# Moving three late Q projections ahead of the FFN's first tile, in an attention and FFN kernel on eight cores

## The chip, the cores and the metric

One Trainium2 chip. The same program runs on 8 of its cores, each on one batch element of its own, and the cores exchange nothing. The metric is the device time in microseconds (us) of the slowest core. The abbreviations are the profile's: PE is the TensorE matmul, PEld its weight load, DVE is VectorE, ACT is ScalarE, POOL is GpSimd, SP is SyncE.

## What is computed

```python
# x: (8, 2048, 1024) float32; 16 heads of 64
xq = rope(x @ wq_w.T + wq_b); xk = rope(x @ wk_w.T + wk_b); xv = x @ wv_w.T + wv_b
attn = softmax(xq @ xk.T / sqrt(64)) @ xv           # per head
x1 = layernorm(x + attn)                            # over the 1024 columns, no scale or shift
w8 = quantize_e4m3(ffn_weight); x8 = quantize_e4m3(x1)
out = layernorm(x1 + x8 @ w8.T + ffn_bias)
```

## The kernel before

**Steps.** The attention of one core is cut into 64 blocks: a pair of heads p (8 pairs) by 256 queries c (8 of them). A block takes eight half steps, one for every 256 keys; two half steps make one step m, so that there are 256 steps, four to a block. In a half step PE makes the scores of the block's queries against 256 keys (four matmuls into a slot of `ps_sc`, L576), ACT takes the exponential of the 128x1024 tile into `PT` (L684), and PE multiplies `PT` with the values (16 matmuls of two half steps in a step, `ps_pv`, L597). ACT runs 512 of these exponentials one behind the other, and each waits for its scores.

**One accumulator.** All blocks but two use the same bank `ps_pv`. When a block ends, at a step that is a multiple of four, DVE runs `norm` (L829, L831, L835): reciprocal, product, addition into the residual `xr`. PE's first value matmul of the next block waits until L831 has read the bank.

**Fills.** The remaining matmuls are cut into jobs that fill PE's time between the attention's matmuls: K, Q and V projections and the halves of the FFN's tiles (F). Each job is written by hand or by a planner into two steps, half of it in each (four matmuls of 128x512, L518 for K and Q, L538 for F). A job uses the one bank `ps_j`: the next can't start until DVE has emptied it. For a Q job DVE adds the bias (L753) and then applies the rotary embedding in four operations (L803 to L818). In an even step the fill comes behind the value matmuls on PE, in an odd step ahead of them. The planner's part ends with step 163. From step 164 the lists `F_AT` and `_late` (L138, L139) say by hand where a job starts: F tile t takes the four steps from `F_AT[t]`, and a Q job two. Steps without a fill are called bare here.

**An FFN tile** of 128 rows (t of 16) goes through: BN1, the statistics of `xr` (two bn_stats and an aggregate on DVE, L860 to L863); RS1, a logarithm and an exponential on ACT (L644, L648) for two tiles together; YQ, the quantization to fp8 on DVE (L872); T, eight transposing matmuls at step `F_AT[t] - 1` into the slot of `ps_sc` that the next scores would take (L553), emptied half by ACT (L676) and half by DVE (`yqT`, L792), with the next step's scores waiting for both; the two F jobs, each with an evacuation on DVE into `zf` (L775); the bias, added by a DMA of POOL; BN2, RS2 and OUT, the same statistics on `zf` and the scaling (L916), and then a store by SP. Tiles 14 and 15 come after the last step. A part of their statistics is taken in quarters earlier (`QUARTER_AT`, L880).

**Order on an engine.** Every engine runs its queue in order. Within a step DVE's queue is: the T evacuation, job evacuations, YQ, OUT, norm, rope, BN1, quarters, BN2. On ACT it is: the first exponential, the T evacuation, the logarithms, the second exponential, the roots.

Of the kernel before, what the change touches and what calls it, by code (L numbers as in the profile page):

```python
# [134 lines left out]


T_AT = {}
F_AT = (170, 174, 178, 182, 196, 200, 204, 208, 222, 226, 232, 236, 248, 252)  # L138
_late = [(186, 4, 2), (188, 5, 2), (190, 6, 2), (192, 7, 2), (212, 4, 3), (214, 5, 3), (216, 6, 3), (218, 7, 3)]  # L139
for _t, _m in enumerate(F_AT):  # L140
    while _late and _late[0][0] < _m:
        _m0, _p, _c = _late.pop(0)
# [21 lines left out]
def at(table, m, what):  # L164
    table.setdefault(m, []).append(what)

for _t, (_bn, _rs, _yq) in enumerate(((164, 167, 167), (165, 167, 172), (166, 170, 176), (167, 170, 180),
                                      (178, 185, 186), (183, 185, 196), (195, 199, 202), (197, 199, 204),  # L170
                                      (209, 212, 214), (210, 212, 224), (226, 229, 230), (227, 229, 234),
                                      (241, 244, 245), (242, 244, 248))):
    at(BN1, _bn, _t)
    at(YQ, _yq, _t)
    if _t % 2 == 0:
        at(RS1, _rs, len(GROUPS))
        GROUPS.append((_t, _t + 1))
for _t, (_bn, _rs, _out) in enumerate(((179, 182, 184), (182, 184, 186), (185, 188, 190), (201, 203, 204),
                                       (205, 207, 208), (211, 213, 218), (221, 223, 224), (223, 225, 228),
                                       (233, 235, 236), (237, 239, 240), (243, 245, 248), (245, 248, 252))):  # L180
    at(BN2, _bn, _t)
    at(RS2, _rs, _t)
    at(OUT, _out, _t)
GROUPS += [(14,), (15,)]
GROUP_OF = {t: gi for gi, ts in enumerate(GROUPS) for t in ts}
QUARTER_AT = {168: (14, 0), 170: (14, 1), 171: (15, 0), 172: (15, 1)}

EVAC = {}
for _j in range(len(JOBS)):
# [67 lines left out]
def build_nc():  # L257
# [72 lines left out]
    with ExitStack() as ctx:  # L330
# [408 lines left out]
        def _(e):  # L739
# [119 lines left out]
            def bn_tile(src, slot, done, count):  # L859
                e.bn_stats(bn[:, slot, 0:6], src[:, 0:512]).then_inc(done, 1)  # L860
                e.bn_stats(bn[:, slot, 6:12], src[:, 512:1024]).then_inc(done, 1)  # L861
                e.wait_ge(done, count + 2)
                e.bn_aggr(mv[:, slot, :], bn[:, slot, :]).then_inc(done, 1)  # L863
# [11 lines left out]
            def quarter(t, q):  # L875
                if q == 2:
                    e.wait_ge(nrm, NRM_DONE[BLOCK_OF[5, 7]])
                elif q < 2:
                    e.wait_ge(nrm, NRM_DONE[BLOCK_OF[3, 7]])
                return e.bn_stats(bnq[:, t - TAIL, 6 * q:6 * q + 6], xr[:, t, q * 256:(q + 1) * 256])  # L880
# [21 lines left out]
            for m in range(-1, NPER):  # L902
# [31 lines left out]
                for i in BN1.get(m, ()):  # L934
# [3 lines left out]
                    bn_tile(xr[:, i, :], i % 4, bn1, 3 * i)  # L938
                if m in QUARTER_AT:
                    quarter(*QUARTER_AT[m]).then_inc(bn_q, 1)  # L940
                for i in BN2.get(m, ()):
# [83 lines left out]
```

## Time and profile before

| | us |
|---|---|
| median of 3 runs | 601.3 (601.22 to 602.3) |
| the profiled execution | 601.16 |
| its span, slowest core (6) | 599.6 |
| spans of its eight cores | 596.2 to 599.6 |

Busy shares of the slowest core's span: PE 93%, ACT 87%, DVE 63%, PEld 60%, POOL 6%. The 1.56 us between the profiled time and the span lie outside of the first and last instruction. A timeline row gives a start, a length, an engine, a line of the kernel, an operation, and how many instructions in a row were merged; in brackets stands the idle time of the engine before it with what ended it. A row of stretches gives the busy time of PE, PEld, DVE, ACT and POOL, then PEclk, the granted share of TensorE's full 2.4 GHz clock (0.50 is the lower level, 1.2 GHz).

### The profile page before, as it was taken

How to read it: one execution, taken by the hardware profiler on the slowest of the kernel's cores; microseconds unless marked ns; L12 is line 12 of the kernel's file. 1: busy time of each engine (PE TensorE's matmuls, PEld its weight loads, DVE VectorE, ACT ScalarE, POOL GpSimd, SP SyncE). 2: the span in 40 equal slices, each digit the busy share in tenths (PEclk: the TensorE clock that was granted, in tenths of full speed). 3: DMA queues.
4: the chain of work that ended last, by engine and by line, in shares of the span. 5: the costliest groups of instructions: out<-in, count | busy, mean ns of one | idle time of the engine just before them, and what ended most of it. 6: DMA issues, size and time to landing. Idle time of an engine off the chain costs nothing.

```text
span 599.6 us, 22131 instructions; the slowest of 8 cores (596.2 to 599.6 us)
## 1 busy us (share of the span) xinstructions
PE 557.8 (93%) x8122; PEld 359.1 (60%) x8122; DVE 380.2 (63%) x892; ACT 519.5 (87%) x596; POOL 36.9 (6%) x64
## 2 busy tenths in 40 slices
PE   7688999999999999999999999799999998897964
PEld 3455567577567667677666775455555655554631
DVE  0333756666766666678667776746876676666466
ACT  1377899999999999999999999889999998999944
POOL 9001000001000000001000000001001000100000
PEclk9999999999999999999999999899999998999888
DMA  7999914002201300402200000023402620532253
GB/s 125 171 251 276 282 45 90 3 3 41 51 3 20 73 3 5 88 21 54 37 21 20 20 3 3 1 38 58 120 38 37 143 37 37 130 84 74 107 106 142
DMA packets 14023, 42.88 MB, mean 72 GB/s; under 512 B 1952, under 2 KB 2080, under 8 KB 12896
## 3 DMA queue, kind: packets, MB, share of 16 engines
q0 software_dynamic: 8304, 28.05, 23.3%
q1 hardware_dynamic: 5616, 13.41, 6.8%
q8 instruction: 70, 1.15, 0.8%
q14 instruction: 33, 0.27, 0.1%
HBM read 43.56 MB, written 8.39 MB: 87 GB/s over the span
## 4 chain that ended last, share of the span: by engine, by line
PE 81%; DVE 7%; issue 5%; ACT 4%; DMA 2%; DVEq 0%; ACTq 0%; POOL 0%; POOLq 0%
PE ps_sc L576 21%; PE ps_pv L597 20%; PE ps_j L518 18%; PE ps_j L528 10%; PE ps_j L538 8%; ACT PT L684 3%; DMA xT<-xTc 2%; PE ps_sc L553 1%; DVE bn L860 1%; DVE bn L861 1%; DVE yq L872 1%; PE ps_sc L597 1%; DVE on_s L831 0%; DVE t L806 0%; DVE zf L783 0%
## 5 line engine op out<-in xcount | busy, mean ns | idle before, releaser
L684 ACT ACTIVATE PT<-ps_sc 128x1024 bf16<-128x1024 f32 x512 | 497.0, 1023 | 39.8 <-PE ps_sc L576 25.4
L597 PEld LDWEIGHTS ps_pv<-va,PT 128*128 128x128 bf16 x3968 | 147.0, 98 | 56.1 <-issue 40.2
L597 PE MATMUL ps_pv<-va,PT 128*128 128x65 bf16 x3968 | 169.6, 195 | 4.8 <-DVE on_s L831 2.5
L576 PE MATMUL ps_sc<-qT,kT 64*128 64x256 bf16 x2048 | 161.4, 274 | 11.5 <-ACT PT L684 5.1
L576 PEld LDWEIGHTS ps_sc<-qT,kT 64*128 64x128 bf16 x2048 | 79.2, 94 | 71.7 <-issue 55.7
L528 PE MATMUL ps_j<-wv,xT 128*128 128x128 bf16 x1024 | 67.2, 219 | 1.8 <-ACT raw L667 1.1
L518 PE MATMUL ps_j<-xT,wq 128*128 128x512 bf16 x248 | 63.4, 379 | 1.8 <-ACT raw L667 1.4
L518 PE MATMUL ps_j<-xT,wk 128*128 128x512 bf16 x248 | 63.4, 380 | 0.2
L528 PEld LDWEIGHTS ps_j<-wv,xT 128*128 128x128 bf16 x1024 | 57.7, 98 | 8.8 <-issue 8.2
L538 PE MATMUL ps_j<-wfq,yqT 128*128 128x512 bf16 x232 | 61.1, 387 | 0.1
L803 DVE TENSOR_TENSOR t<-raw,tab_s 128x512 bf16<-128x512 bf16 (+1 forms) x66 | 27.6, 417 | 50.6 <-ACT raw L667 36.5
L775 DVE SCALAR_TENSOR_TENSOR zf<-xr,rstd,ps_j 128x512 f32<-128x512 f32 x28 | 20.9, 747 | 34.3 <-PE ps_j L538 34.2
L765 DVE TENSOR_TENSOR va<-ps_j,bv_s 128x512 bf16<-128x512 f32 x32 | 22.2, 694 | 30.6 <-PE ps_j L528 18.4
L835 DVE TENSOR_TENSOR xr<-xr,on_s 128x256 f32<-128x256 f32 x64 | 27.2, 425 | 11.4 <-DVE on_s L831 11.4
L518 PEld LDWEIGHTS ps_j<-xT,wq 128*128 128x128 bf16 x248 | 19.8, 97 | 24.2 <-issue 8.3
L518 PEld LDWEIGHTS ps_j<-xT,wk 128*128 128x128 bf16 x248 | 19.8, 97 | 22.0 <-issue 6.3
L753 DVE TENSOR_SCALAR raw<-ps_j,bq_s 128x512 bf16<-128x512 f32 x28 | 21.0, 750 | 16.0 <-PE ps_j L518 16.0
L538 PEld LDWEIGHTS ps_j<-wfq,yqT 128*128 128x128 bf16 x232 | 19.1, 99 | 19.3 <-issue 5.1
L831 DVE TENSOR_TENSOR on_s<-ps_pv,rc_s 128x256 f32<-128x256 f32 x62 | 26.4, 425 | 6.5
L753 DVE TENSOR_SCALAR raw<-ps_j,bk_s 128x512 bf16<-128x512 f32 x28 | 21.0, 750 | 14.3 <-PE ps_j L518 14.3
L806 DVE STREAM_SHUFFLE t<-t 128x256 f32<-128x256 f32 (+1 forms) x66 | 28.6, 434 | 1.0 <-issue 0.4
L479 POOL DMA_DIRECT2D zf<-bfrep x14 | 12.2, 874 | 257.0 <-DVE zf L775 257.0
(73 smaller groups left out, 330.3 us busy)
## 6 DMA issues: line engine op xcount, KB each, us to landing
xr<-x POOLq DMA_DIRECT2D x8, 1024.0 KB, 48.8
zf<-bfrep POOLq DMA_DIRECT2D x16, 512.0 KB, 5.9
out<-zf SPq DMA_DIRECT2D x15, 512.0 KB, 3.0
xT<-xTc POOLq DMA_DIRECT2D x8, 512.0 KB, 22.5
wst<-wfh SPq DMA_DIRECT2D x16, 256.0 KB, 2.7
wk<-wkg POOLq DMA_DIRECT2D x8, 256.0 KB, 4.2
wq<-wqg POOLq DMA_DIRECT2D x8, 256.0 KB, 6.2
wv<-wvg POOLq DMA_DIRECT2D x8, 256.0 KB, 4.9
```

What stands on the lines that cost most here:

```text
L518: i = e.matmul(ps, w[:, cc, :], xT[:, 2 * c:2 * c + 2, cc, :], start=(cc == 0), stop=(cc == NC - 1))
L528: i = e.matmul(ps[:, k * 128:(k + 1) * 128], xT[:, 2 * v + k // 2, cc, (k % 2) * 128:(k % 2 + 1) * 128], wv[:, p % 2, cc, :], start=(m == ...
L538: i = e.matmul(ps, yqT[:, t % 2, cc, :], wfq[:, cc, c2 * 512:(c2 + 1) * 512], start=(cc == 0), stop=(cc == NC - 1))
L576: i = e.matmul(ps_sc[:, slot(n), half * 512 + k * 256:half * 512 + k * 256 + 256], kT[r0:r0 + 64, p % 4, kt * 128:(kt + 1) * 128], qT[r0:r ...
L597: i = e.matmul(acc_of(b)[:, a:a + 65], PT[:, n % 4, half * 512 + k * 256 + t * 128:half * 512 + k * 256 + (t + 1) * 128], va[:, p % 4, kt, ...
L684: e.activation(PT[:, n % 4, :], ps_sc[:, slot(n), :], AF.Exp, bias=SHIFT, scale=0.125).then_inc(exp_done, 1)
L753: e.tensor_scalar_add(raw[:, u % 2, :], ps, bias_s[:, p:p + 1]).then_inc(dve_out, 1)
L765: e.tensor_add(dst, ps.rearrange("p (t h d) -> p t h d", t=4, d=64), bv.to_broadcast([128, 4, 2, 64])).then_inc(dve_out, 1)
L803: e.tensor_mul(t1[:, 0:w], raw[:, u % 2, 0:w], tab[:, c, 0, at0:at0 + w]).then_inc(rope, 1)
L806: e.stream_shuffle(t3[:, 0:w].bitcast(F32), t2[:, 0:w].bitcast(F32), mask=SWAP).then_inc(rope, 1)
L831: e.tensor_mul(on, acc[:, :, :, 0:64], rc.to_broadcast([128, 2, 2, 64])).then_inc(nrm, 1)
L835: e.tensor_add(xsl, xsl, on).then_inc(nrm, 1)
```

## The change

Only the hand-written tables change; the work done is the same. The jobs Q(4,2), Q(5,2) and Q(6,2) go from steps 186, 188 and 190 to 164, 166 and 168, and Q(7,2) from 192 to 188. The F tiles 0 to 3 start at 172, 176, 180 and 184 where they started at 170, 174, 178 and 182. (The four steps that the title of the change speaks of are half steps: two of the steps as counted here.) Before, the bare steps were 164 to 169, 194 and 195; after, they are 170, 171 and 190 to 195. The transposes of tiles 0 to 3 go from 169, 173, 177, 181 to 171, 175, 179, 183. Statistics, quantization and output of tiles 0 to 5 are moved with them, and the four quarters go from 168 to 172 to 190 to 193.

```diff
-F_AT = (170, 174, 178, 182, 196, 200, 204, 208, 222, 226, 232, 236, 248, 252)
-_late = [(186, 4, 2), (188, 5, 2), (190, 6, 2), (192, 7, 2), (212, 4, 3), (214, 5, 3), (216, 6, 3), (218, 7, 3)]
+F_AT = (172, 176, 180, 184, 196, 200, 204, 208, 222, 226, 232, 236, 248, 252)
+_late = [(164, 4, 2), (166, 5, 2), (168, 6, 2), (188, 7, 2), (212, 4, 3), (214, 5, 3), (216, 6, 3), (218, 7, 3)]
...
-for _t, (_bn, _rs, _yq) in enumerate(((164, 167, 167), (165, 167, 172), (166, 170, 176), (167, 170, 180),
-                                      (178, 185, 186), (183, 185, 196), (195, 199, 202), (197, 199, 204),
+for _t, (_bn, _rs, _yq) in enumerate(((162, 168, 169), (166, 168, 174), (171, 175, 178), (173, 175, 182),
+                                      (178, 187, 190), (185, 187, 194), (195, 199, 202), (197, 199, 204),
...
-for _t, (_bn, _rs, _out) in enumerate(((179, 182, 184), (182, 184, 186), (185, 188, 190), (201, 203, 204),
+for _t, (_bn, _rs, _out) in enumerate(((181, 184, 186), (184, 186, 188), (187, 189, 190), (201, 203, 204),
...
-QUARTER_AT = {168: (14, 0), 170: (14, 1), 171: (15, 0), 172: (15, 1)}
+QUARTER_AT = {190: (14, 0), 191: (14, 1), 192: (15, 0), 193: (15, 1)}
```

## Rows read from the trace of the kernel before

**Rows 1.** Spans and granted clock of two of the eight cores.

```profile
core 1: 596.2 us, clock 0.989
...
core 6: 599.6 us, clock 0.980
```

**Rows 2.** The page's chain that ended last, and its costliest group.

```profile
PE 81%; DVE 7%; issue 5%; ACT 4%; DMA 2%; DVEq 0%; ACTq 0%; POOL 0%; POOLq 0%
...
L684 ACT ACTIVATE PT<-ps_sc 128x1024 bf16<-128x1024 f32 x512 | 497.0, 1023 | 39.8 <-PE ps_sc L576 25.4
```

**Rows 3.** Timeline of ACT, core 6, around steps 157 to 172.

```profile
360.09 17.90 ACT L684 ACTIVATE PT<-ps_sc 128x1024 bf16<-128x1024 f32 x18 [0.39 <-PE ps_sc L576]
...
374.22 3.77 ACT L684 ACTIVATE PT<-ps_sc 128x1024 bf16<-128x1024 f32 x4
...
388.46 1.02 ACT L684 ACTIVATE PT<-ps_sc 128x1024 bf16<-128x1024 f32 x1 [1.46 <-PE ps_sc L576]
```

**Rows 4.** Timeline of PE, core 6: value matmuls of steps 163 and 165, scores of 170.

```profile
373.07 0.67 PE L597 MATMUL ps_pv<-va,PT 128*128 128x65 bf16 x16
...
377.11 0.87 PE L597 MATMUL ps_pv<-va,PT 128*128 128x65 bf16 x16 [1.33 <-DVE on_s L831]
...
387.70 1.03 PE L576 MATMUL ps_sc<-qT,kT 64*128 64x256 bf16 x8 [0.97 <-DVE yqT L792]
```

**Rows 5.** Timeline of DVE, core 6: a Q job, norm, BN1 and the T0 evacuation.

```profile
373.41 0.75 DVE L753 TENSOR_SCALAR raw<-ps_j,bq_s 128x512 bf16<-128x512 f32 x1 [1.10 <-PE ps_j L518]
...
376.26 0.18 DVE L829 RECIPROCAL rc_s<-ps_pv 128x4 f32<-128x4 f32 x1
...
377.48 0.69 DVE L860 BATCH_NORM_STATS2 bn<-xr 128x6 f32<-128x512 f32 x1
...
378.99 0.67 DVE L860 BATCH_NORM_STATS2 bn<-xr 128x6 f32<-128x512 f32 x1
...
386.78 0.67 DVE L792 CAST yqT<-ps_sc 128x512 bf16<-128x512 f32 x1
```

**Rows 6.** Busy time and granted clock of stretches, core 6.

```profile
377.60:380.80 3.20, 3.20 (x39) 1.97 (x36) 2.99 (x7) 2.49 (x4) 0.00 (x0) 0.50 0.02 5
...
387.60:391.00 3.40, 3.30 (x28) 1.81 (x28) 0.18 (x1) 2.12 (x4) 0.00 (x0) 0.50 0.00 0
```

**Rows 7.** Timeline of ACT, core 1: starts of steps 164, 170 and 196.

```profile
374.36 3.77 ACT L684 ACTIVATE PT<-ps_sc 128x1024 bf16<-128x1024 f32 x4
...
387.83 1.02 ACT L684 ACTIVATE PT<-ps_sc 128x1024 bf16<-128x1024 f32 x1 [1.25 <-PE ps_sc L576]
...
442.85 3.06 ACT L684 ACTIVATE PT<-ps_sc 128x1024 bf16<-128x1024 f32 x3
```

**Rows 8.** Timeline of ACT, core 6: steps 194 to 212.

```profile
440.37 2.85 ACT L684 ACTIVATE PT<-ps_sc 128x1024 bf16<-128x1024 f32 x3
...
444.77 6.00 ACT L684 ACTIVATE PT<-ps_sc 128x1024 bf16<-128x1024 f32 x6
...
460.95 0.60 ACT L676 ACTIVATE yqT<-ps_sc 128x512 bf16<-128x512 f32 x1 [0.30 <-PE ps_sc L553]
...
479.47 1.02 ACT L684 ACTIVATE PT<-ps_sc 128x1024 bf16<-128x1024 f32 x1
```

**Rows 9.** Timeline of ACT, core 6: bare steps from 240 on.

```profile
541.36 8.36 ACT L684 ACTIVATE PT<-ps_sc 128x1024 bf16<-128x1024 f32 x9
...
549.61 1.11 ACT L684 ACTIVATE PT<-ps_sc 128x1024 bf16<-128x1024 f32 x1
```

**Rows 10.** Granted clock in two later stretches, core 6.

```profile
500.20:503.60 3.40, 3.40 (x30) 1.60 (x28) 0.99 (x3) 1.94 (x2) 0.00 (x0) 0.51 0.02 5
...
554.80:558.20 3.40, 3.28 (x41) 2.66 (x42) 2.14 (x3) 2.94 (x4) 0.00 (x0) 0.51 0.02 5
```

**Rows 11.** Granted clock of steps 164 to 170, core 1.

```profile
374.30:389.80 15.50, 10.72 (x184) 6.75 (x180) 11.23 (x28) 13.94 (x19) 0.00 (x0) 1.00 0.00 1
```

**Rows 12.** Granted clock in the bare steps from 240 on, core 7.

```profile
541.30:554.40 13.10, 10.38 (x172) 6.04 (x168) 9.44 (x21) 13.10 (x20) 0.86 (x1) 1.00 0.34 83
```

## The prediction

> **What bounds the kernel now.** I read the spans of the cores first. They lie from 596.2 us (core 1) to 599.6 us (core 6) [rows 1], although all run the same program, so 3 us depend on something that is not the same on every core. The page then names PE as 81% of the chain that ended last, and ACT's 512 exponentials as the costliest group, with 497.0 us busy and 39.8 us idle before them [rows 2]. Both are close to full, so I take the exponentials as the kernel's clock hand: every step is two of them, and the time is the sum of the steps.
>
> Two rates come out of the timeline of ACT. From step 157 to step 164 every step has a fill, and seven steps take 374.22 - 360.09 = 14.13 us, 2.02 us each: PE sets that, as its matmuls follow each other with no gap there. In bare steps nine exponentials take 549.61 - 541.36 = 8.25 us, 0.917 each, so a step is 1.83 us and ACT sets it [rows 3, 9]. The number of bare steps between 164 and 196 is eight before and eight after, so the two rates alone give no change. Only stalls can.
>
> The stalls of the stretch from step 164 to step 196 are these. On core 6 it lasts 444.77 - 374.22 = 70.55 us, on core 1 442.85 - 374.36 = 68.49 us [rows 3, 7, 8]. At step 165 PE idles 1.33 us on L831, because DVE came to norm late, behind a Q job; in step 170 PE's scores wait 0.97 us for T0's evacuation on DVE, which stood behind norm and a quarter and started only at 386.78 us [rows 4, 5]. ACT idles 1.46 us from that [rows 3]. Behind both places core 6's clock is granted at 0.50, for 3.2 us and 3.4 us, with PE busy throughout [rows 6]. Core 1 has the waits, 1.25 us of ACT's idling at step 170, and its clock stays at 1.00 [rows 7, 11]. The difference of the two cores in this stretch, 70.55 - 68.49 = 2.06 us for two falls, prices one fall in a thin stretch at about 1.0 us.
>
> **The change part by part.** I rebuild the stretch from step 164 to step 196 from rows where the same pattern already runs.
>
> Steps 164 to 169 with three Q jobs: 6 x 2.02 = 12.1 us, and what DVE adds. A Q job holds DVE from 373.41 to 376.26, 2.85 us; norm 1.22 us (to 377.48); one BN1 1.51 us (to 378.99) [rows 5]. Four steps with two jobs, one norm and one BN1 need 5.70 + 1.22 + 1.51 = 8.43 us of DVE, and four filled steps last 8.07 us: DVE is over-full by 0.36 us. BN1 of tile 0 goes to step 162, so the job of 163 would be taken 0.35 us later than at 373.41, and norm starts at 376.61 instead of 376.26. In the trace PE's value matmuls start 0.85 us behind the start of norm (377.11 against 376.26) [rows 4, 5], so at 377.46. With a fill in step 165 PE comes to them two filled steps behind 373.07, at 377.10 [rows 4]. The wait is about 0.35 us, and it is paid in full, since filled steps have no slack. The same repeats at 168 and 169 behind BN1 of tile 1: 0.7 us together. Its bounds are 0 (if the job evacuations overlap more tightly) and 1.4 us (each twice as late). The emptying of `ps_j` itself is hidden: a job ends 2 us before the next starts, and 0.75 us of L753 with 0.7 us of lateness still fits. If that cover went, each late 0.1 us would be PE's. Subtotal 12.8 us.
>
> Steps 170 and 171, bare, with T0 at the end: the same form as 194 and 195 with T4, 444.77 - 440.37 = 4.40 us [rows 8]. T0 now stands three steps behind a norm, where before it stood one behind it. That is the main gain: the wait for DVE and what follows it fall away. What is late next is DVE itself. Carrying the reckoning on, the job of 165 is taken at 377.83, BN1 of tile 1 ends at 382.19, the job of 167 and norm at 386.26, and the job of 169, with a YQ of some 0.7 us between its evacuation and its rope, at 389.8. Step 171 starts at 374.2 + 12.8 + 1.8 = 388.8, and T's evacuation follows about 0.8 us behind the start, at 389.6. The two meet within 0.2 us, and this is the thinnest margin in the sum; I add nothing for it.
>
> Steps 172 to 187, the F tiles 0 to 3 with T1 to T3: before, steps 196 to 211 hold the same sequence, 479.47 - 444.77 = 34.70 us [rows 8]. There, one of three transposes (T6) found its quantized tile 0.5 us late, because a BN stood two steps ahead of it and YQ one step ahead; ACT idled 0.30 us and DVE's half was late [rows 8]. After the change T1 and T3 stand like this (BN1 of tile 3 in 173 and YQ in 174; BN2 of tile 0 in 181 and YQ in 182). One more such delay than in the model row: 34.7 + 0.5 = 35.2 us, bounds 34.7 and 35.7.
>
> Steps 188 and 189 with Q(7,2): 2 x 2.02 = 4.0 us. Steps 190 to 194, bare: 5 x 1.83 = 9.2 us. The norm in 192 finds DVE free: the job of 189, YQ, OUT and quarters are done some 0.1 us before it. Step 195 with T4 as before: 4.40 - 1.83 = 2.6 us [rows 8, 9]. Logarithms and roots on ACT cost 0.2 us a pair in bare steps, hardly anything in filled ones; all of RS1 and RS2 here now stand in filled steps.
>
> The rest is hidden. The four quarters are in bare steps, where DVE has room. The DMAs of POOL (bias of tiles 0 to 3) and SP's stores of tiles 0 and 1 are two steps later, with the same distance of four to six steps to their readers, since BN2 and OUT move with them; store 2 stays at 190, and tile 4's evacuation, at 197, waits only for store 0 (step 186). Q jobs at 164 to 168 overwrite query slots last read at steps 135 to 151, so they wait for nothing. If any of these covers were gone it would cost at most the wait of one step.
>
> Sum: 12.8 + 4.4 + 35.2 + 4.0 + 9.2 + 2.6 = 68.2 us. Against core 6's 70.55 that is -2.35 us, against core 1's 68.49 only -0.3 us. Core 6 then has a span of 597.2 us, with its two later falls of the clock left in place [rows 10]. The other cores start below it and also lose what falls they have in steps 165 to 172; the lowest, core 1, has none and would end at 596.2 - 0.3 = 595.9 us, so core 6 stays the slowest but for chance. The profiled execution was 601.16 us, so 598.8 us; the median of the runs is 0.14 us above it: **598.9 us**.
>
> **The clock.** On core 6 the granted clock fell behind a stretch in which PE paused for 1.33 us, and in the bare steps from 240 on only at 554.8 us, at their end; on core 7 it stayed at 1.00 there [rows 4, 6, 10, 12]. So I take it that what counts is a bare stretch with a stall in it. The change trades six bare steps with two stalls for six with none and a T at the end. I take no fall at 171 (T4 behind two bare steps cost 4.40 us, with nothing left over for one [rows 8]) and one on some core at 190 to 196, which is hidden in the maximum as long as that core isn't the slowest.
>
> The Trainium skill speaks against this. Its page "TensorE: Matmul & The Clock Gate", section "A second HAM failure mode: psum-queue depth-cycling", describes a kernel whose TensorE idles briefly between groups of matmuls often enough that its clock swings between the two levels, and it pays for each return. By that rule six bare steps in a row would be thin enough wherever they stand.
>
> **The rivals.** (B) The falls move with the gap. Then steps 190 to 197 have on nearly every core what 164 to 171 have now. For it: core 6's fall at 554.8 us in just such a row of bare steps. Against it: core 7, without one there [rows 12]. Price: 1.0 us for each of two falls, so 68.2 + 2.0 = 70.2 us on the slowest core, 600.9 us.
>
> (C) Slower: DVE's queue stays over-full up to T0. Place: step 171, where `yqT` L792 stands behind the job of 169, YQ and rope. From the point where it starts over 0.5 us behind the end of the transposes, the scores of step 172 wait for it, as those of step 170 did: 1.46 us of ACT's idling, a fall of the clock behind that with 1.0 us, and the 1.4 us bound of steps 164 to 169 in place of 0.7. Together 68.2 + 1.46 + 1.0 + 0.7 = 71.4 us, and with one fall in the new gap 72.4 us: 603.1 us. Against it: DVE catches up in step 170, which has no job.
>
> (D) More than forecast: DVE's lateness costs nothing, and the falls at 500.2 and 554.8 us don't happen on the slowest core, as they hang on a chance that differs by core [rows 10]. Price: 0.7 us of DVE's term and, of two falls at 1.0 us, about one, as the end then goes to another core: 598.8 - 1.7 = 597.1 us.
>
> (E) The change only shifts the same bare steps and the undisturbed step sum is all there is: core 1's -0.3 us on every core, 601.0 us. That holds if the falls happen at new places with the same total, and so it shares its mark with B.
>
> **How the numbers follow.** The forecast case (598.1 to 600.1 us, from the bounds of the DVE term, 0 to 1.4, and of T1 and T3) has 0.50; D 0.20; B with E 0.22; C 0.08. The range for 8 in 10 reaches from 597.4 to 601.2 us, over most of B and part of D. A measurement of this kernel can tell 0.2%, 1.2 us, from no change: below 600.1 us is faster, above 602.5 us slower. The forecast and D are faster, and a little of B: 0.72. Most of B and E is the same: 0.21. C: 0.07.
>
> **What would show it.** In the profile after: T0's evacuation on DVE starts right behind the transposes and no wait of the scores on L792 near 391 us; value matmuls at 165 and 169 waiting 0.3 to 0.4 us on L831; about 3.0 us for steps 175 and 183 and 2.5 for 179; bare steps 190 to 194 at 1.83 us; granted clock 1.00 from 374 to 392 us on all cores; the stretch from step 164 to 196 at 68.2 us, with cores closer together. Wrong would be a granted clock of 0.50 at 430 to 446 us on several cores (B), or DVE late at step 171 (C).

## The result and the profile after

The changed kernel takes 598.15 us (median of 4 runs, 598.13 to 598.5) against 601.26 us of the kernel before on the same occasions. The ratio is 0.9951 with a 95% interval of 0.9937 to 0.9965: faster by 3.1 us, where 2.4 us were forecast. Executions in which the cores of one die showed a lower clock and a longer time than the others are left out of every ratio and median here. The profiled execution took 598.13 us. Spans of its cores:

```profile
core 1: 596.6 us, clock 0.988
core 2: 593.4 us, clock 0.991
core 3: 595.6 us, clock 0.991
...
core 6: 594.0 us, clock 0.991
core 7: 596.5 us, clock 0.989
```

Core 6, the slowest before, is now among the fast ones, and cores 1 and 7 stand out. On the page of the slowest core, the idle time ahead of the exponentials (L684) went from 39.8 us [rows 2] to 36.5, and ahead of the value matmuls (L597) from 4.8 us to 3.0; the busy times hardly moved. Before, then after:

```profile
L597 PE MATMUL ps_pv<-va,PT 128*128 128x65 bf16 x3968 | 169.6, 195 | 4.8 <-DVE on_s L831 2.5
```

```profile
L684 ACT ACTIVATE PT<-ps_sc 128x1024 bf16<-128x1024 f32 x512 | 496.6, 1025 | 36.5 <-PE ps_sc L576 22.2
...
L597 PE MATMUL ps_pv<-va,PT 128*128 128x65 bf16 x3968 | 168.5, 194 | 3.0 <-ACT PT L684 1.6
```

The timeline of ACT, core 6 (start, length, what, idle before), answers to [rows 3, 8]. The rows at 373.35, 386.21, 390.45, 425.51, 429.63 and 441.20 begin with steps 164, 170, 172, 188, 190 and 196.

```profile
373.35 1.94 ACT L684 ACTIVATE PT<-ps_sc 128x1024 bf16<-128x1024 f32 x2
...
386.21 2.85 ACT L684 ACTIVATE PT<-ps_sc 128x1024 bf16<-128x1024 f32 x3 [0.18 <-PE ps_sc L576]
389.05 0.60 ACT L676 ACTIVATE yqT<-ps_sc 128x512 bf16<-128x512 f32 x1
...
390.45 1.95 ACT L684 ACTIVATE PT<-ps_sc 128x1024 bf16<-128x1024 f32 x2
...
425.51 1.94 ACT L684 ACTIVATE PT<-ps_sc 128x1024 bf16<-128x1024 f32 x2
...
429.63 10.19 ACT L684 ACTIVATE PT<-ps_sc 128x1024 bf16<-128x1024 f32 x11
...
441.20 1.03 ACT L684 ACTIVATE PT<-ps_sc 128x1024 bf16<-128x1024 f32 x1
```

T0's evacuation at 389.05 has no wait behind it any more: the 1.46 us of ACT's idling at step 170 are gone. The stretch from step 164 to step 196 takes 441.20 - 373.35 = 67.85 us in place of 70.55 us. On core 1 it is 442.19 - 374.19 = 68.00 us, against 68.49 us before, when core 1 was the one core without a fall of the clock, that is without a time at 0.50 of it, there [rows 7, 11]:

```profile
374.19 1.94 ACT L684 ACTIVATE PT<-ps_sc 128x1024 bf16<-128x1024 f32 x2
...
442.19 1.94 ACT L684 ACTIVATE PT<-ps_sc 128x1024 bf16<-128x1024 f32 x2
```

The stretches of core 1 with their granted clock (the third number from the end) tell what is left:

```profile
374.20:442.20 68.00, 63.02 (x907) 37.99 (x905) 48.63 (x106) 64.93 (x82) 3.49 (x4) 1.00 0.25 56
497.60:501.00 3.40, 3.40 (x28) 1.67 (x24) 1.01 (x3) 1.95 (x3) 0.00 (x0) 0.51 0.02 5
```

There is no fall in the rearranged stretch, on this core or any other; before, seven of the eight cores had one or two there. The two slowest cores, 1 and 7, are those on which the clock fell behind T8, at 497.5 us.

So the gain has two parts. What was shorter without any fall is small, 68.49 - 68.00 = 0.5 us on core 1. The rest, 70.55 - 67.85 - 0.5 = 2.2 us on core 6, came with the falls of the clock. The experiments ask what each hangs on.

### The profile page after: what moved, and what is told of

The parts are those of the page before. It is cut to its first block, busy times and chain, and to the rows that moved or that the text cites. A ratio compares the mean times of both kernels' runs of the same rounds, so it can differ in the third digit from the quotient of the medians.

```text
span 596.6 us, 22131 instructions; the slowest of 8 cores (593.4 to 596.6 us)
## 1 busy us (share of the span) xinstructions
PE 555.4 (93%) x8122; PEld 357.1 (60%) x8122; DVE 380.1 (64%) x892; ACT 519.5 (87%) x596; POOL 36.7 (6%) x64
## 4 chain that ended last, share of the span: by engine, by line
PE 81%; DVE 6%; issue 5%; ACT 4%; DMA 2%; DVEq 0%; POOL 0%; ACTq 0%; POOLq 0%
PE ps_sc L576 21%; PE ps_pv L597 20%; PE ps_j L518 19%; PE ps_j L528 10%; PE ps_j L538 8%; ACT PT L684 3%; DMA wq<-wqg 2%; PE ps_sc L553 1%; DVE bn L860 1%; DVE bn L861 1%; DVE yq L872 1%; PE ps_sc L597 1%; DVE zf L783 0%; ACT yqT L676 0%; ACT raw L667 0%
## 5 line engine op out<-in xcount | busy, mean ns | idle before, releaser
L684 ACT ACTIVATE PT<-ps_sc 128x1024 bf16<-128x1024 f32 x512 | 496.6, 1025 | 36.5 <-PE ps_sc L576 22.2
L597 PEld LDWEIGHTS ps_pv<-va,PT 128*128 128x128 bf16 x3968 | 145.8, 98 | 53.7 <-issue 37.9
L597 PE MATMUL ps_pv<-va,PT 128*128 128x65 bf16 x3968 | 168.5, 194 | 3.0 <-ACT PT L684 1.6
L576 PE MATMUL ps_sc<-qT,kT 64*128 64x256 bf16 x2048 | 160.1, 272 | 11.7 <-ACT PT L684 5.6
L576 PEld LDWEIGHTS ps_sc<-qT,kT 64*128 64x128 bf16 x2048 | 78.6, 94 | 71.5 <-issue 55.9
L831 DVE TENSOR_TENSOR on_s<-ps_pv,rc_s 128x256 f32<-128x256 f32 x62 | 26.3, 425 | 6.5
L753 DVE TENSOR_SCALAR raw<-ps_j,bk_s 128x512 bf16<-128x512 f32 x28 | 21.0, 750 | 14.7 <-PE ps_j L518 14.7
L753 DVE TENSOR_SCALAR raw<-ps_j,bq_s 128x512 bf16<-128x512 f32 x28 | 21.0, 749 | 14.0 <-PE ps_j L518 13.6
L479 POOL DMA_DIRECT2D zf<-bfrep x14 | 12.2, 873 | 254.1 <-DVE zf L775 254.1
```

The source lines that it names most:

```text
L576: i = e.matmul(ps_sc[:, slot(n), half * 512 + k * 256:half * 512 + k * 256 + 256], kT[r0:r0 + 64, p % 4, kt * 128:(kt + 1) * 128], qT[r0:r ...
L597: i = e.matmul(acc_of(b)[:, a:a + 65], PT[:, n % 4, half * 512 + k * 256 + t * 128:half * 512 + k * 256 + (t + 1) * 128], va[:, p % 4, kt, ...
L684: e.activation(PT[:, n % 4, :], ps_sc[:, slot(n), :], AF.Exp, bias=SHIFT, scale=0.125).then_inc(exp_done, 1)
L753: e.tensor_scalar_add(raw[:, u % 2, :], ps, bias_s[:, p:p + 1]).then_inc(dve_out, 1)
L831: e.tensor_mul(on, acc[:, :, :, 0:64], rc.to_broadcast([128, 2, 2, 64])).then_inc(nrm, 1)
```

## Experiments

**One: the clock alone.** The schedule of the kernel before, with TensorE kept busy in its bare steps.

```diff
+FILLER = (164, 165, 166, 167, 168, 169)
...
+                if m in FILLER:
+                    evicted(e, max(j for j in range(len(JOBS)) if JEND[j] < m and bank(j) == ("job", 0)))
+                    for cc in range(2):
+                        e.matmul(ps_j.ap(), wq[:, 3, cc, :], xT[:, 6:8, cc, :], start=True, stop=True)
```

> The kernel before, with two surplus matmuls of 128x512 into the free bank ps_j added behind the value matmuls of each of its bare steps 164 to 169. Nothing of the schedule moves. If the half clock at steps 165 to 172 comes from TensorE's thin work in these steps, the granted clock stays at 1.00 there on all eight cores and the stretch from step 164 to step 196 takes about 68.5 us on every core, as on core 1 of the kernel before (70.55 on core 6). T0's evacuation stays late: ACT idles about 1.3 us at step 170. The time falls by about 1 to 2 us, to 599.3 to 600.3. If the falls were only a side effect, the stretch stays at 70 to 71 us on most cores and the time at 601.2.

Measured: 599.4 us, ratio 0.9973 (0.9963 to 0.9983), some 1.6 us faster by work that nobody needs. The stretch of core 6, from 374.72 to 443.70 us, PE's wait for the late norm, and ACT's waits at step 166 and behind T0 (this kernel's L689 is L684, L577 is L576, L598 is L597, L836 is L831):

```profile
374.72:443.70 68.98, 63.99 (x918) 38.40 (x916) 48.72 (x107) 64.78 (x81) 3.49 (x4) 1.00 0.24 56
```

```profile
377.61 0.66 PE L598 MATMUL ps_pv<-va,PT 128*128 128x65 bf16 x16 [1.25 <-DVE on_s L836]
```

```profile
379.18 2.85 ACT L689 ACTIVATE PT<-ps_sc 128x1024 bf16<-128x1024 f32 x3 [0.69 <-PE ps_sc L577]
...
388.62 1.02 ACT L689 ACTIVATE PT<-ps_sc 128x1024 bf16<-128x1024 f32 x1 [1.25 <-PE ps_sc L577]
```

The stretch is 69.0 to 69.2 us on all eight cores, none with a fall. It is 0.5 us above the expected 68.5: the two surplus matmuls stand ahead of step 166's scores on PE, behind the late norm, and ACT idles 0.69 us there in place of core 1's 0.26 us before. The late evacuation stays, with its 1.25 us. PE's wait for the norm at step 165 stays too, 1.25 us in place of 1.33. So it was TensorE's thin work in steps 164 to 169 that brought the half clock, and the wait with surplus matmuls around it didn't. Filling these steps brings half of the change's gain with no other edit, after paying 0.5 us for the surplus matmuls.

**Two: the F tiles later, the Q jobs not moved ahead.** The edit is to the changed kernel.

```diff
-_late = [(164, 4, 2), (166, 5, 2), (168, 6, 2), (188, 7, 2), (212, 4, 3), (214, 5, 3), (216, 6, 3), (218, 7, 3)]
+_late = [(188, 4, 2), (190, 5, 2), (192, 6, 2), (194, 7, 2), (212, 4, 3), (214, 5, 3), (216, 6, 3), (218, 7, 3)]
...
-QUARTER_AT = {190: (14, 0), 191: (14, 1), 192: (15, 0), 193: (15, 1)}
+QUARTER_AT = {165: (14, 0), 166: (14, 1), 167: (15, 0), 170: (15, 1)}
```

> One part alone: the F tiles 0 to 3 start at 172, 176, 180 and 184, but the Q jobs stay late (188, 190, 192, 194), so that steps 164 to 171 are all bare. If the main part of the gain is that T0 stands three steps behind a norm, steps 170 and 171 take 4.2 to 4.4 us with the granted clock at 1.00, and only the stall at step 165 behind the late norm stays, with a fall on two or three cores behind it: the stretch takes 67.8 us on undisturbed cores and 68.5 on those with the fall, and the time is 598.3 to 599.2. If it is the filling of steps 164 to 169 that brought the gain, the falls stay on most cores at 376 to 392 us and the time is 600.5 to 601.5.

Measured: ratio 0.9979 (0.9970 to 0.9987), 599.7 us, 1.3 us faster, between the two readings. The stretch came close to the first of them, 68.15 us (441.92 - 373.77 on core 6), 68.1 to 68.4 on all cores, and steps 170 and 171 with T0 take 4.3 us on all, with no fall: T0's distance from the norm is enough for that part, without the Q jobs. Four cores had a fall behind step 165, at 377.5 to 379.7 us, and it cost at most 0.3 us there:

```profile
378.10:381.50 3.40, 3.40 (x47) 2.51 (x46) 1.74 (x5) 3.35 (x4) 0.00 (x0) 0.51 0.02 5
```

```profile
373.77 3.77 ACT L684 ACTIVATE PT<-ps_sc 128x1024 bf16<-128x1024 f32 x4
378.14 4.70 ACT L684 ACTIVATE PT<-ps_sc 128x1024 bf16<-128x1024 f32 x5 [0.60 <-PE ps_sc L576]
```

Five exponentials in 4.70 us is ACT's own bare rate, in spite of the half clock: the bare steps leave PE enough room. What took the gain back came behind the stretch, which the expectation left out:

```profile
441.92 3.95 ACT L684 ACTIVATE PT<-ps_sc 128x1024 bf16<-128x1024 f32 x4
447.51 3.04 ACT L684 ACTIVATE PT<-ps_sc 128x1024 bf16<-128x1024 f32 x3 [1.64 <-PE ps_sc L576]
```

On DVE (core 0) T4's evacuation, the late Q(7,2) job with its rope and BN1 stand in one row ahead of the norm of step 196, and PE waits 1.40 us for it:

```profile
441.31 0.75 DVE L753 TENSOR_SCALAR raw<-ps_j,bq_s 128x512 bf16<-128x512 f32 x1 [0.26 <-PE ps_j L518]
...
445.70 0.18 DVE L829 RECIPROCAL rc_s<-ps_pv 128x4 f32<-128x4 f32 x1
```

```profile
446.56 0.66 PE L597 MATMUL ps_pv<-va,PT 128*128 128x65 bf16 x16 [1.40 <-DVE on_s L831]
```

Steps 196 to 219 take 52.4 us here, 51.1 us before, where Q(7,2) stood at 192 and its rope was done in time. So this stall is the variant's own, from Q(7,2) at 194, and the time of 599.7 us doesn't price the F tiles alone. It does show a second use of moving Q jobs ahead: it keeps a rope out of the last steps ahead of 196.

**Three: the Q jobs ahead, the F tiles where they were.** The edit is to the kernel before.

```diff
-_late = [(186, 4, 2), (188, 5, 2), (190, 6, 2), (192, 7, 2), (212, 4, 3), (214, 5, 3), (216, 6, 3), (218, 7, 3)]
+_late = [(164, 4, 2), (166, 5, 2), (168, 6, 2), (188, 7, 2), (212, 4, 3), (214, 5, 3), (216, 6, 3), (218, 7, 3)]
...
-for _t, (_bn, _rs, _yq) in enumerate(((164, 167, 167), (165, 167, 172), (166, 170, 176), (167, 170, 180),
+for _t, (_bn, _rs, _yq) in enumerate(((162, 167, 168), (165, 167, 172), (170, 174, 176), (172, 174, 180),
...
-QUARTER_AT = {168: (14, 0), 170: (14, 1), 171: (15, 0), 172: (15, 1)}
+QUARTER_AT = {186: (14, 0), 187: (14, 1), 190: (15, 0), 191: (15, 1)}
```

> The other part alone: the three Q jobs fill steps 164 to 169, but the F tiles start at 170, 174, 178 and 182 as before, so T0 stands at 169, one step behind a norm, with a Q job's rope and a quantization also ahead of it on DVE. By the theory of the late evacuation DVE reaches yqT about 2 us late, ACT idles 1.5 to 2 us around step 170, and the stretch takes about 70 us on all cores, though the granted clock stays at 1.00 (PE is full): 600.0 to 600.6 us. If thin work alone were the cause, all falls are gone and the time is near 598.5 us.

Measured: ratio 0.9980 (0.9972 to 0.9989), 599.6 us, between the two readings. No fall on any core, and the stretch is 69.1 us (442.39 - 373.29) on core 6, 69.0 to 69.1 on the others.

```profile
377.70 3.07 ACT L684 ACTIVATE PT<-ps_sc 128x1024 bf16<-128x1024 f32 x3 [0.18 <-PE ps_sc L576]
381.45 0.20 ACT L644 ACTIVATE lnv<-mv 128x2 f32<-128x2 f32 x1 [0.68 <-DVE mv L863]
...
386.17 0.60 ACT L676 ACTIVATE yqT<-ps_sc 128x512 bf16<-128x512 f32 x1 [0.44 <-PE ps_sc L553]
```

The lateness I had expected at one place is spread over three: the logarithm of step 167 waits 0.68 us for BN1 (at a place that this variant chose), ACT idles 0.44 us for PE's transposes, which came late behind YQ, and 0.58 us behind T1 at 173. The reckoning was 0.9 us too large: YQ, late itself, delays the transposes, so that DVE is nearer to the evacuation when they end. Either part alone brings 1.2 to 1.3 us, both together 2.5 to 3.1.

**Four: DVE's over-full queue.** The changed kernel, with DVE relieved in steps 162 and 166; it leaves most columns out of the statistics of two tiles, so their output is wrong.

```diff
+                    if i < 2:
+                        e.bn_stats(bn[:, i, 0:6], xr[:, i, 0:16]).then_inc(bn1, 1)
+                        e.bn_stats(bn[:, i, 6:12], xr[:, i, 512:528]).then_inc(bn1, 1)
...
```

> The changed kernel with the statistics BN1 of tiles 0 and 1 taken over 16 columns in place of 512 in each of their two instructions (so the output's rows of these two tiles are not the reference's). This takes about 1.1 us of DVE out of each of steps 162 and 166. If DVE's over-full queue is what steps 164 to 169 lose, they take 12.1 to 12.2 us in place of 12.85 and the whole is 0.7 us shorter, about 597.4 us. If the loss is in the Q jobs or the norms themselves, they stay at 12.85.

Measured: steps 164 to 169 take 385.61 - 373.38 = 12.23 us on core 4 (12.1 to 12.2 on all), as expected with DVE as the cause, and the time is 597.7 us, ratio 0.9949 (0.9936 to 0.9962).

```profile
373.38 5.97 ACT L684 ACTIVATE PT<-ps_sc 128x1024 bf16<-128x1024 f32 x6
379.56 3.04 ACT L684 ACTIVATE PT<-ps_sc 128x1024 bf16<-128x1024 f32 x3 [0.21 <-PE ps_sc L576]
...
385.61 2.86 ACT L684 ACTIVATE PT<-ps_sc 128x1024 bf16<-128x1024 f32 x3
```

So 0.6 us of that stretch are DVE's. In the whole time the difference to the changed kernel, 0.0002 in the ratios, can't be told; the stretch shows it.

**Five: a stall within the bare steps.** The changed kernel, with the norm of step 192 made late.

```diff
...
+                    if m == 192:
+                        for k in range(4):
+                            e.bn_stats(junk[:, k, :], xr[:, TAIL, 0:256])
```

> The changed kernel with four surplus bn_stats of 128x256 on DVE (about 1.5 us) ahead of the norm of step 192, in the middle of its bare steps 190 to 195. It asks what makes the clock fall: bare steps as such, or a stall inside them. If a stall is needed, PE now waits 1.0 to 1.4 us on L831 at step 193 and the granted clock falls to 0.50 somewhere from 436 to 446 us on two or more cores, where the changed kernel had no fall on any. If bare steps alone decide it, there is still no fall, and steps 190 to 195 are longer only by the wait itself, at most 0.7 us, as ACT has scores in hand.

Measured: PE waits 1.42 us, and the clock falls behind it on six of eight cores, at 436.2 to 438.7 us. PE and the stretch of the fall on core 6 (L598 is L597, L832 is L831):

```profile
436.83 1.00 PE L598 MATMUL ps_pv<-va,PT 128*128 128x65 bf16 x16 [1.42 <-DVE on_s L832]
```

```profile
436.90:440.30 3.40, 3.40 (x46) 2.52 (x47) 1.76 (x4) 2.49 (x3) 0.00 (x0) 0.50 0.00 0
```

Steps 190 to 195 take 12.0 and 12.2 us on the two cores without a fall, 12.4 to 12.7 us on five with one, and 13.2 us on core 7, whose fall is twice as long; the changed kernel has 11.6 to 11.7 us. A fall among bare steps thus costs 0.2 to 0.7 us over the stall's own 0.5. The single time of this kernel was 599.9 us beside 600.3 us of the kernel before. So these six bare steps brought no fall by themselves on any of the 16 core spans of the changed kernel's two profiles, and a stall of 1.4 us among them brought one on six of eight cores. Whether a stall of that size is always needed is another question, taken up under "The clock" below.

**Six: T0's evacuation late again, and nothing else.** The same four instructions ahead of T0's evacuation.

```diff
...
+                if m == 171:
+                    for k in range(4):
+                        e.bn_stats(junk[:, k, :], xr[:, TAIL, 0:256])
```

> The changed kernel with the same four surplus bn_stats (about 1.5 us of DVE) ahead of T0's evacuation at step 171, which puts back only the lateness of yqT on DVE and leaves fills, bare steps and all positions as they are. If the late evacuation is what the kernel before paid for at step 169, step 171 takes 3.7 to 3.9 us in place of 2.42, with ACT idle about 1.3 us behind it, and the clock falls on several cores at 386 to 396 us, with 1 to 2 us more on these in filled steps 172 to 174. If the lateness is hidden, step 171 stays below 2.7 us. If only the number of bare steps matters for the clock, it stays at 1.00.

Measured: 599.5 us beside 600.3 us of the kernel before, one run each. Step 171 takes 3.52 us, ACT idles 0.99 us behind it, on all cores, each some 0.3 us less than expected. The clock fell on two of them only, 2 and 7, where several were expected. Core 6 without a fall, then core 7 with one (L685 is L684, L577 is L576):

```profile
390.32 1.02 ACT L685 ACTIVATE PT<-ps_sc 128x1024 bf16<-128x1024 f32 x1
392.33 3.96 ACT L685 ACTIVATE PT<-ps_sc 128x1024 bf16<-128x1024 f32 x4 [0.99 <-PE ps_sc L577]
```

```profile
391.73 1.94 ACT L685 ACTIVATE PT<-ps_sc 128x1024 bf16<-128x1024 f32 x2 [0.99 <-PE ps_sc L577]
395.27 3.04 ACT L685 ACTIVATE PT<-ps_sc 128x1024 bf16<-128x1024 f32 x3 [1.60 <-PE ps_sc L577]
```

The lateness costs 3.52 - 2.42 = 1.1 us; what the steps that follow recover is 0.2 us, as the stretch is 68.7 to 69.1 us on the cores without a fall. A fall in the filled steps costs 1.5 us more: step 172 is 395.27 - 391.73 = 3.54 us in place of 2.02, and the stretch is 70.4 us on both cores.

**Seven to ten: what is left.** The changed kernel once more; with surplus matmuls in bare steps 220, 221, 246 and 247; with the change's idea applied to tiles 8 and 9; and with both.

> The changed kernel once more, unchanged, on the chip of the next three: about 598.1 us, 0.995 of the kernel before. On slow cores of a run a fall of the clock at about 497 us, behind T8, makes the span; no core shows one from step 164 to 196.

> The changed kernel with two surplus matmuls into the free bank ps_j in each of the bare steps 220, 221, 246 and 247. If the slowest core is now set by falls of the clock behind T8 and T12, no core has one from 490 to 560 us, the spread of the spans shrinks to about 2 us and the time falls by 0.7 to 1.2 us, to 597.0 to 597.4. If the surplus matmuls hold up the scores more than the falls cost, the time stays at 598.1 or rises.

```diff
+FILLER = (220, 221, 246, 247)
...
```

> The same idea as the change, applied once more: F tiles 8 and 9 start at steps 224 and 228 in place of 222 and 226 (YQ of tile 9 at 226), so T8 and T9 stand at 223 and 227, three steps behind a norm. T8 should take 2.4 to 2.5 us in place of 2.92 and T9 2.5 to 3.0 in place of 3.46; steps 220 to 231 lose 1.0 to 1.4 us on every core, and the falls behind T8 (1.4 us on the cores that have them) go as well: 596.0 to 596.8 us. If the distance to norm were not the cause, the steps with T8 and T9 would keep 2.9 and 3.4 us, and the time 598.1.

```diff
-F_AT = (172, 176, 180, 184, 196, 200, 204, 208, 222, 226, 232, 236, 248, 252)
+F_AT = (172, 176, 180, 184, 196, 200, 204, 208, 224, 228, 232, 236, 248, 252)
...
-                                      (209, 212, 214), (210, 212, 224), (226, 229, 230), (227, 229, 234),
+                                      (209, 212, 214), (210, 212, 226), (226, 229, 230), (227, 229, 234),
```

> The last two together: F tiles 8 and 9 two steps later and surplus matmuls in bare steps 220 to 223, 246 and 247. If the two gains are one and the same at T8, this is within 0.4 us of the variant with the moved tiles alone, better only by the fall behind T12 on the cores that have it: 595.6 to 596.6 us.

| kernel | us (runs) | ratio to before | 95% interval |
|---|---|---|---|
| changed kernel again | 598.8 (5 runs) | 0.9958 | 0.9944 to 0.9973 |
| surplus matmuls at 220, 221, 246, 247 | 597.5 (5) | 0.9945 | 0.9931 to 0.9959 |
| tiles 8 and 9 two steps later | 596.9 (5) | 0.9933 | 0.9921 to 0.9945 |
| both | 597.4 (5) | 0.9936 | 0.9924 to 0.9948 |

The changed kernel again had no fall from step 164 to 196 on any core, one behind T8 on core 3, at 498.0 us, and one behind step 245 on core 2. With the surplus matmuls no core has a fall from 490 to 560 us, and the spans lie between 594.0 and 595.6 us. That they did it isn't shown: where these steps are unchanged such falls are few and by chance, and the intervals of the two ratios overlap. The timeline of the moved tiles (core 0) against that of the changed kernel (core 6):

```profile
497.20 2.86 ACT L684 ACTIVATE PT<-ps_sc 128x1024 bf16<-128x1024 f32 x3 [0.26 <-PE ps_sc L576]
500.05 0.60 ACT L676 ACTIVATE yqT<-ps_sc 128x512 bf16<-128x512 f32 x1
...
507.86 1.02 ACT L684 ACTIVATE PT<-ps_sc 128x1024 bf16<-128x1024 f32 x1 [0.17 <-PE ps_sc L576]
508.78 0.59 ACT L676 ACTIVATE yqT<-ps_sc 128x512 bf16<-128x512 f32 x1
```

```profile
497.14 3.04 ACT L684 ACTIVATE PT<-ps_sc 128x1024 bf16<-128x1024 f32 x3 [0.40 <-PE ps_sc L576]
...
504.79 0.60 ACT L676 ACTIVATE yqT<-ps_sc 128x512 bf16<-128x512 f32 x1 [0.49 <-PE ps_sc L553]
```

T8 and T9 take 2.60 and 2.46 us in place of 2.92 and 3.46. But step 221, bare and just behind the norm of 220, takes 2.21 us, 0.4 more than a bare step: that norm stands behind a Q job's rope, and its stall is still there; on core 3 the clock fell behind it, at 498.0 us. Steps 220 to 231 lose 0.9 us, less than the 1.0 to 1.4 expected, and the time 596.9 us is 0.1 us above the expected band. Both together are no better, at 597.4 us 0.8 us above their expected band: the surplus matmuls make step 221 longer by 0.4 us, for a fall that seldom comes. The kernel with the moved tiles has the lowest time here, but its interval overlaps those of both kernels with surplus matmuls. Its interval and that of the changed kernel in the same comparison touch only at 0.9944 to 0.9945; the changed kernel's first interval reaches further, to 0.9937, so a lead over the changed kernel is likely and small.

## Why the prediction held, and where its steps missed

**The sum.** Read off the timeline of core 6 above: steps 164 to 169 took 386.21 - 373.35 = 12.86 us (12.8 forecast), 170 and 171 took 4.24 (4.4), 172 to 187 took 35.06 (35.2), 188 and 189 took 4.12 (4.0), 190 to 195 took 11.57 (11.8). Together 67.85 against 68.2. Terms taken from stretches where the same pattern already ran were good to 0.3 us. The measured 598.15 us lies at the lower edge of the forecast case; its 598.1 us is too high for the two bounds named, which together reach down to 598.9 - 0.7 - 0.5 = 597.7 us.

**The DVE term** was right in size and partly wrong in place. DVE's rows of core 1 are the reckoning nearly to the hundredth (norm was put at 376.61):

```profile
376.60 0.17 DVE L829 RECIPROCAL rc_s<-ps_pv 128x4 f32<-128x4 f32 x1
...
389.15 0.42 DVE L818 TENSOR_TENSOR qT<-t,t 128x512 bf16<-128x512 bf16 x1 [0.17 <-DVE t L806]
389.68 0.69 DVE L792 CAST yqT<-ps_sc 128x512 bf16<-128x512 f32 x1
```

But the step "the emptying of `ps_j` itself is hidden" failed. On PE (core 1) the value matmuls of step 164 follow the scores at once, and the fill, which could start some 0.55 us behind them at 374.7, starts at 374.97. It waits for the evacuation of its bank on DVE:

```profile
373.76 0.75 DVE L753 TENSOR_SCALAR raw<-ps_j,bq_s 128x512 bf16<-128x512 f32 x1
```

```profile
374.18 0.67 PE L597 MATMUL ps_pv<-va,PT 128*128 128x65 bf16 x16
374.97 1.02 PE L518 MATMUL ps_j<-xT,wq 128*128 128x512 bf16 x4
...
377.45 0.66 PE L597 MATMUL ps_pv<-va,PT 128*128 128x65 bf16 x16
```

L753 starts at 373.76, 0.35 us late, and ends at 374.51. So about 0.25 us of each 0.35 us are paid at the bank, and only the last 0.1 us at norm, where the prediction looked for 0.3 to 0.4 us. The total is the same, since both wait for the same late queue; experiment four confirmed its size and its owner.

**T0** was the thinnest margin: DVE at 389.8, the transposes at 389.6. DVE was free at 389.15 + 0.42 = 389.57 and took the evacuation at 389.68, as soon as the transposes allowed. Rival C, with this as its place, did not happen. Experiment six priced its lateness: 1.1 us in place of the 1.46 that C took from the row before, as there PE had lost ground already.

**T1 and T3** came as said, 2.97 and 2.82 us, with T2 at 2.52.

**The clock.** That no fall would be at 171 held. "One on some core at 190 to 196" did not come in either profile of the changed kernel, 16 core spans, and so B didn't happen. E had the falls move with the same total. From 300 to 560 us the eight cores had 13 falls before and two in each profile of the changed kernel.

The step behind it, that "what counts is a bare stretch with a stall in it", was argued from two rows. For the rearranged stretch it is borne out: the stall without thin work around it brought no fall on any core (experiment one), bare steps without it none, and both together six of eight (experiment five). As a rule it is too strong. Before the fall at 554.8 us on core 6 [rows 10], in the bare steps from 240 on, PE's longest pause was 0.27 us, and 0.52 us where the clock fell (before, core 6):

```profile
553.86 0.39 PE L576 MATMUL ps_sc<-qT,kT 64*128 64x256 bf16 x4 [0.27 <-ACT PT L684]
554.78 0.98 PE L553 MATMUL ps_sc<-eye,yq 128*128 128x128 fp8e4 x8 [0.52 <-ACT PT L684]
```

The clock fell at this place on 13 of the 80 core spans in the ten profiles that leave steps 240 to 247 as they are. Behind T8 it fell with no pause above 0.65 us (after, core 1, at 497.5 us):

```profile
497.46 1.03 PE L576 MATMUL ps_sc<-qT,kT 64*128 64x256 bf16 x8 [0.65 <-DVE yqT L792]
```

So a long stall in the middle of bare steps made a fall likely, and shorter pauses brought one on some cores. Nor is the length of the pause enough to tell: in experiment six PE paused 1.6 us for T0's evacuation, behind only two bare steps, and the clock fell on two of eight. Why steps 190 to 195, which end with a T and its pause of 0.52 us as well, had none stays open.

**The price of a fall**, 1.0 us, was a term of the wrong kind: it is no constant. In bare steps it was 0 to 0.3 us (experiment two) or 0.2 to 0.7 (experiment five), in filled ones 1.5 us (experiment six). Core 6 before had one of each sort: up to step 170 it loses 14.24 - 13.47 = 0.8 us on core 1, behind it 1.3 us [rows 3, 7], hence the mean of 1.0 us. The use of this price was harmless, since the stretch's own rows gave the sum.

**Which core is the slowest** is the step that failed for the total. "Core 6 stays the slowest but for chance", with its falls at 500 and 555 us, gave a span of 597.2 us. In the changed kernel core 6 had neither of these and a span of 594.0 us; cores 1 and 7 had the one behind T8, which costs 1.5 us there, and set the end at 596.6 us. The falls of later steps hang on no core: behind T8 they were on cores 4 and 6 before, on 1 and 7 after and on 3 in the second profile of the changed kernel. A core's arrival at step 164 varies as much, and the prediction kept it as it was. Core 6 came there at 374.22 us before and at 373.35 us after, and the eight cores after range from 372.87 to 374.81 us, with no fall on any from 30 us on up to there; what sets it isn't shown. Core 3, the last to arrive, ended at 595.6 us without a fall from there to 560 us. So the span is the longest of eight draws of both. That it came out about 0.6 us below the forecast span is luck as far as the prediction goes, and explains most of the difference between the 2.4 us forecast and the 3.1 us measured. Half of D's mechanism, fewer of the later falls on the slowest core, thus did happen, while its other half (DVE free of charge) did not.

The prediction weighed the Trainium skill's page "TensorE: Matmul & The Clock Gate", section "A second HAM failure mode: psum-queue depth-cycling", which describes a TensorE that idles briefly between groups of matmuls so often that its clock swings between its levels. This case agrees in part. TensorE's pauses of 0.2 us in the bare steps 190 to 194 left the clock at 1.00 after, while pauses of 0.27 us and one of 0.52 us in the bare steps from 240 on went ahead of a fall on core 6 before.

## What to carry to other kernels

Where work moves from one gap to another, price what else must run there and not its amount: the number of thin steps stayed the same here, and the gain was in taking late handovers (norm, the transposes' evacuation) out of them, most of it because the clock then stayed up. Put a tile's evacuation into the step farthest from the recurring item on the same engine, and count the engine's time over one period of the pattern: 8.43 us of VectorE's work in 8.07 us already costs TensorE 0.35 us each time. Where cores that run the same program differ by falls of the clock and by their arrival at a stretch, forecast the longest of the draws, not the core that happened to be slowest.

## What the runs showed of the hardware

Surplus matmuls that only kept TensorE busy made the kernel before faster by 0.27% (0.9973, 0.9963 to 0.9983): useless work was cheaper than the half clock behind idle TensorE. One pause of 1.25 us left the clock at 1.00 on all eight cores with surplus matmuls around it; one of 1.42 us among bare steps brought it down on six of eight. The half clock can cost almost nothing where ScalarE sets the pace: in bare steps at 0.51 of the clock, five exponentials still ran at their 0.92 us each. In filled steps one fall cost 1.5 us.
